# Causal attention and FFN on eight cores: score tiles in batches of three, weighted sums in their own batch's turn

**Profiler page.** How to read it: one execution, slowest core, us unless ns; L and a number is a source line. 1 busy time by engine, 2 the same in 40 slices (tenths; PEclk the granted TensorE clock), 3 DMA queues, 4 the chain that set the end, 5 groups by cost and what they waited for, 6 DMA issues and landing times.

```text
span 1299.5 us, 31096 instructions; the slowest of 8 cores (1289.9 to 1299.5 us)
## 1 busy us (share of the span) xinstructions
PE 1209.3 (93%) x12544; PEld 711.0 (55%) x12544; DVE 470.2 (36%) x949; ACT 685.5 (53%) x777; POOL 239.4 (18%) x256
## 2 busy tenths in 40 slices
PE   2788999999999999999969899999899989998997
PEld 1554675867668576776835544444344434443443
DVE  5874343243333324333336546412221222122212
ACT  4666888988888888888846621111211121112111
POOL 2022212222221213210025687200000000000000
PEclk9998999999999999999979999999999999999999
DMA  8763445535444454520032238521442144214401
GB/s 265 226 210 118 139 143 157 199 112 173 133 154 152 134 180 136 191 101 8 8 105 70 70 123 264 206 92 65 146 154 89 65 146 154 90 65 146 153 26 65
DMA packets 70668, 170.02 MB, mean 131 GB/s; under 512 B 24192, under 2 KB 24448, under 8 KB 70528
## 3 DMA queue, kind: packets, MB, share of 16 engines
q1 hardware_dynamic: 70528, 168.04, 40.3%
HBM read 136.55 MB, written 27.26 MB: 126 GB/s over the span
## 4 chain that ended last, share of the span: by engine, by line
PE 86%; DVE 7%; issue 3%; DMA 2%; ACT 1%; SPq 0%; DVEq 0%; ACTq 0%
PE ps L676 26%; PE ps L516 13%; PE ps L695 13%; PE ps L591 10%; PE ps L560 10%; PE ps L506 9%; PE ps L601 4%; DVE bst_sb L782 2%; DMA xt<-x 1%; DVE bsr L877 1%; DMA oall<-on 1%; DVE rg L865 1%; DVE x L885 1%; PE ps L611 0%; DVE on L869 0%
## 5 line engine op out<-in xcount | busy, mean ns | idle before, releaser
L738 ACT ACTIVATE pt<-ps 128x1024 bf16<-128x1024 f32 x576 | 528.9, 974 | 124.7 <-PE ps L560 113.6
L676 PE MATMUL ps<-x2t,gu 128*128 128x512 bf16 x1536 | 341.6, 384 | 12.2 <-DVE hT L963 11.8
L676 PEld LDWEIGHTS ps<-x2t,gu 128*128 128x128 bf16 x1536 | 151.2, 99 | 196.2 <-issue 22.7
L591 PEld LDWEIGHTS ps<-vg,pt 128*128 128x128 bf16 x4352 | 168.4, 98 | 64.0 <-issue 33.1
L516 PE MATMUL ps<-xatt,wsl 128*128 128x512 bf16 x768 | 196.8, 386 | 6.5 <-DVE kt L805 5.4
L759 ACT ACTIVATE sil<-ps 128x512 bf16<-128x512 f32 x96 | 57.0, 597 | 266.8 <-PE ps L676 266.7
L591 PE MATMUL ps<-vg,pt 128*128 128x65 bf16 x4352 | 185.4, 193 | 12.5 <-DVE on L869 10.1
L560 PE MATMUL ps<-qt,kt 64*128 64x256 bf16 (+1 forms) x2304 | 170.4, 267 | 2.7 <-ACT gates_sb L726 1.9
L695 PE MATMUL ps<-wd,hT 128*128 128x512 bf16 x768 | 166.4, 379 | 0.0
L963 DVE TENSOR_TENSOR hT<-sil,ps 128x512 bf16<-128x512 bf16 x96 | 65.8, 688 | 264.8 <-ACT sil L759 264.8
L506 PE MATMUL ps<-wsl,xatt 128*128 128x128 bf16 x2048 | 133.8, 219 | 0.3 <-DVE vg L811 0.2
(11 more groups left out here) (54 smaller groups left out, 555.3 us busy)
## 6 DMA issues: line engine op xcount, KB each, us to landing
gu<-gub SPq DMA_DIRECT2D x96, 512.0 KB, 3.6
xt<-x SPq DMA_DIRECT2D x32, 512.0 KB, 6.5
stage<-wqkv SPq DMA_DIRECT2D x24, 512.0 KB, 4.7
stage<-wgate SPq DMA_DIRECT2D x24, 512.0 KB, 5.5
stage<-wup SPq DMA_DIRECT2D x24, 512.0 KB, 5.8
gub<-wbf SPq DMA_DIRECT2D x48, 256.0 KB, 4.9
stage<-wdown SPq DMA_DIRECT2D x24, 512.0 KB, 5.5
rowbuf<-x SPq DMA_DIRECT2D x16, 512.0 KB, 4.2
```

The lines of the kernel that those rows point to most:

```text
L591: m = t.matmul(o_block()[:, s, h, :], pt[:, tile % 6, c0:c0 + 128], vg[:, g % 2, kb, 65 * h:65 * h + 65], start=(kb == 0 and s == 0 and h ...
L676: m = t.matmul(ps[:, 2 * (n % 2) + w, :], gu[:, n % 4, w, dc, :], x2t[:, c, dc, :], start=(dc == 0), stop=(dc == DC - 1))
L738: a.activation(out=dst, in_=src, func=AF.Exp, scale=0.125)._wait_ge(qk_ok, tile + 1).then_inc(exp_ok, 1)
```

**Starting point.**

- time, median of 3 runs: 1302.34 us
- profiled execution, its own time: 1301.05 us
- its span (slowest core; the others 1289.9 to 1299.1): 1299.5 us
- TensorE matmul busy: 1209.3 us, 93%
- ScalarE busy: 685.5 us, 53%
- of it, the 576 exponentials (L738): 528.9 us
- VectorE busy: 470.2 us, 36%
- mean granted TensorE clock: 0.98 to 0.985
- stretch 380 to 450 us: TensorE, ScalarE, VectorE busy: 69.37, 59.91, 24.15 us

**Reference program.**

```python
# x: tokens (4, 4096, 1024)
def attn(x):                      # H = 16 heads of 64, causal
    x = rmsnorm(x, norm_w)
    q = x @ Wq; k, v = split(x @ Wkv)
    sim = einsum('bhid,bhjd->bhij', q, k) * 64 ** -0.5      # causal mask
    out = einsum('bhij,bhjd->bhid', softmax(sim), v)
    out = sigmoid(x @ Wg) * out                             # one gate per head
    return out @ Wout
def ffn(x):                       # int32 weights, scale 1/127, hidden 3072
    return (silu(x @ wg.T) * (x @ wu.T)) @ wd.T
x = x + layernorm(attn(layernorm(x)))
x = x + layernorm(ffn(layernorm(x)))
```

**Patch.** SLOT_BATCHES splits the tiles of each slot into batches of three and two (27 per head pair in place of 36), and no batch crosses a slot. Projection units are spread by tiles, the parts of the output projection by the size of the batch, and the weighted sums of batch b come at the end of turn b, after the scores of b+1. VectorE normalizes a slot one batch after its end, in place of two.

```diff
-BATCHES_PER_GROUP = TILES_PER_GROUP // 2
-SLOT_END = [(j + 1) * (j + 2) // 2 - 1 for j in range(NSB)]
+SLOT_BATCHES = ((2,), (2, 2), (3, 3), (3, 3, 2), (3, 3, 2, 2), (3,) * 4, (3, 3, 3, 3, 2),
+                (3, 3, 3, 3, 2, 2))
+BATCH_SIZE = [n for sizes in SLOT_BATCHES for n in sizes]
+BATCHES_PER_GROUP = len(BATCH_SIZE)
+BATCH_START = [sum(BATCH_SIZE[:b]) for b in range(BATCHES_PER_GROUP)]
+SLOT_END = [sum(len(z) for z in SLOT_BATCHES[:j + 1]) - 1 for j in range(NSB)]
...
-UNITS_BY_BATCH = [min(2 * NPIECE, -(-2 * NPIECE * (b + 1) // BATCHES_PER_GROUP))
+UNITS_BY_BATCH = [-(-2 * NPIECE * (BATCH_START[b] + BATCH_SIZE[b]) // TILES_PER_GROUP)
                   for b in range(BATCHES_PER_GROUP)]
...
 WO_BY_BATCH = {}
-for _j, _first in enumerate((4, 8, 12, 16, 20, 24, 31)):
+_b = 0
+for _j in range(NSB - 1):
+    _b = max(_b, SLOT_END[_j] + 2)
     _parts = [(i, h, p) for i in (2 * _j, 2 * _j + 1) for h in range(2) for p in range(2)]
-    for _k in range(4):
-        WO_BY_BATCH[_first + _k] = _parts[2 * _k:2 * _k + 2]
-X2_BY_BATCH = {28: 0, 29: 1, 30: 2, 35: 3}
-STATS2_BY_BATCH = {16 + k: k for k in range(4)}
+    while _parts:
+        WO_BY_BATCH[_b] = _parts[:BATCH_SIZE[_b]]
+        _parts = _parts[BATCH_SIZE[_b]:]
+        _b += 1
+X2_BY_BATCH = {20: 0, 21: 1, 25: 2, 26: 3}
+STATS2_BY_BATCH = {12 + k: k for k in range(4)}
...
+def tiles_of(n):
+
+    g, b = divmod(n, BATCHES_PER_GROUP)
+    first = TILES_PER_GROUP * g + BATCH_START[b]
+    return range(first, first + BATCH_SIZE[b])
...
-                for k in range(2):
-                    tile = 2 * b + k
-                    j, i = SLOT_TILES[2 * nb + k]
+                for tile in tiles_of(b):
+                    j, i = SLOT_TILES[tile % TILES_PER_GROUP]
...
                         if unit == 24:
-                            t.wait_ge(x2_ok, 3)
+                            t.wait_ge(x2_ok, 2)
...
-                    elif i == 3:
+                    elif i == 2:
                         t.wait_ge(wo_ev, NWO_ATT)
...
-                if b >= 1:
-                    weighted(b - 1)
-            weighted(NBATCH - 1)
+                weighted(b)
...
-                    tile = 2 * b + k
+                    tile = tiles_of(b)[-2 + k]
...
-                v.wait_ge(pv_ok, 2 * (BATCHES_PER_GROUP * g + SLOT_END[j] + 1))
+                v.wait_ge(pv_ok, tiles_of(BATCHES_PER_GROUP * g + SLOT_END[j])[-1] + 1)
...
-                if slot_of(b - 2):
-                    chain = normalize_slot(*slot_of(b - 2), chain)
+                if slot_of(b - 1):
+                    chain = normalize_slot(*slot_of(b - 1), chain)
```

**Estimate beforehand.** TensorE was taken to set the pace in the seven projecting pairs, ScalarE close behind. 1302 - 14 + 50 + 17 + 14 + 2 = 1371 us, taken as 1360 for overlapping waits; range 1328 to 1390.

**After the run.** Slower: a run takes 5.5% more time than it did.

| | before | after |
|---|---|---|
| time, median (4 runs each, side by side) | 1301.49 us | 1373.10 us |
| ratio, with its 95% interval | | 1.0551 [1.053, 1.0572] |
| profiled execution, its own time | 1301.05 us | 1372.96 us |
| its span (slowest core) | 1299.5 us | 1371.4 us |
| TensorE matmul busy, share of the span | 1209.3 us, 93% | 1196.4 us, 87% |

The kernel became 5.5% slower with the granted clock unchanged. (One of the four runs of the kernel before was a slow one, 1374.74 us, and the ratio leaves it out.) TensorE lost six points of busy share.

The account below looks back on a forecast made before the run.

Parts of the forecast that it names:

- crossing: Projecting pairs, bank 7: TensorE stands 0.9 us for the evacuation between pieces, 8 times in 7 pairs; +50 us.
- The gain from fewer batches: Scores and weighted sums: less switching between kinds of matmul, about 0.2 us a batch, nine fewer in eight pairs; -14 us.
- The third tile's wait for its slot: Projecting pairs, after one-unit batches: third score tile waits 0.3 us for exponentials, 8 batches of 7 pairs; +17 us, perhaps less.
- The last head pair: Output projection: in 14 batches a new unit waits for bank 7, about 1 us each, +14 us; input no sooner, +2.
- the smaller waits might cover each other: Applied to the sum: 1371 us lowered to 1360, as the two smaller waits may partly cover each other.
- The way to the other side: Casts covered, ScalarE's idle 10 us in 70 shrinks by a third, kernel near 1275 us; over 2% faster: 0.05.

**Why the prediction was right, and which of its terms were off.**

The prediction gave 1360 us, 1328 to 1390, slower; the kernel took 1373.10 us, 1.0551 [1.053, 1.0572] of before.

**The main cause.** Each projection piece is two units accumulated in PSUM bank 7, and VectorE must empty the bank before the next piece begins. The new table of units lets 8 batches in each of the 7 head pairs that also project end one piece and begin the next with no other TensorE work in between; such a batch is called a crossing here. With the units of the changed kernel spread so that a batch with two units always holds one whole piece, and nothing else changed, it took 1317.15 us: 56 of the 72 us are these crossings, 1.00 us each. The reverse held too: the kernel before, still with batches of two tiles, given 28 such crossings took 1337.46 us against 1302.15; its seven projecting pairs grew by 32.9 us, 1.18 a crossing. The prediction counted the same 56 and priced each at 0.9 us, a cast of 0.69 and two hand-overs of 0.1, 50 us in all: right in kind and number, low in price. The timeline shows 1.11 us, 62 in all. The cast starts 0.27 us after the moment at which TensorE would have started its next group, takes 0.69, and TensorE starts 0.15 after it; the two hand-overs together are 0.42 us and not 0.2.

The Trainium skill, PSUM — Partial Sum Buffer, section "PSUM bank collisions raise a hardware error", asks for PSUM to be semaphore-guarded by bank and quadrant. By that rule the wait can't just be dropped; it can be covered by other work between the pieces. No run here shows a collision. That the guard costs next to nothing where other work lies between the pieces is shown: with whole pieces in a batch, TensorE waited 0.5 us for the casts of `kt` in seven pairs, where the changed kernel waited 21.5.

**The gain from fewer batches** was put at 0.2 us for a batch, 14 us over eight pairs, from the fixed part of scores and weighted sums. The timeline shows 0.21 us: three tiles take 1.62 us of scores and weighted sums and two take 1.15. In the seven pairs the steps of TensorE without their waits shrink by 12 us. The Trainium skill, TensorEngine Tiling (Array Packing), section "Key Properties", says that a change of tiling mode drains TensorE. The scores use half of the array's rows at a time and the matmuls around them all of them; the trace agrees in so far as their fixed part, with 0.76 us for three tiles and 0.55 for two, is 0.13 us. No run separates the drain from the rest of it.

**The third tile's wait for its slot** was put at 0.3 us in 56 batches, 17 us. There are three score tiles in PSUM in rotation, so the third tile of a batch needs the slot of the last tile of the batch before. After a batch with one projection unit the step from scores to projection takes 1.15 us where it takes 0.76 without the wait. Over the seven pairs these waits are 19 us in the changed kernel and 23 with whole pieces.

**Where the intended gain went.** With whole pieces, batches of three took 542.8 us over the seven pairs, and batches of two in the same order took 545.6. The steps of the two traces say why so little is left: 12 us are saved, 23 go to the third tile's wait, and the waits in all other steps fall from 26 to 13 us.

**The other waits, with the order of the weighted sums**, were not in the sum, and the prediction says nothing of what the new order does to them: this is the step that it had not thought of. Each batch's weighted sums now come in its own turn, and a slot is normalized earlier. With batches of two tiles and only this changed, the kernel took 1310.46 us, 1.0058 [1.0036, 1.008], 8 us more than before, and TensorE's waits before weighted sums (for masks, exponentials and the bank of the slot before) were 20.1 us against 12.2. In the changed kernel they are 7.0 us. So these 8 us can't be added to its account: its turns are longer, and the waits that were not in the sum fell. That the longer turns are the reason is argued; no run has batches of three in the old order.

**The last head pair** was put at 14 us for 14 evacuation waits and 2 us for an input that lands no sooner, less its share of the saving. It grew from 114.6 to 127.1 us, 12.5 us where these terms make 14. TensorE waited 14 times, 14.0 us, for VectorE's copy out of bank 7 (3 times, 3.0 us, before), and 12.9 us for transposed attention rows (9.5 before; between cores this wait differs by up to 6 us). Spreading the projection units in whole pieces left this pair at 127.1 us, so it is a loss apart from the main one. That the parts in threes cause it is read from the trace; no run put them back in twos.

**The sum and the forecast.** In the traces the seven pairs and the last add up so, in us:

| term | predicted | in the traces |
|---|---|---|
| crossings | +50 | +62 |
| third tile's wait | +17 | +19 |
| fewer batches | -14 | -12 in the seven pairs |
| all other waits of TensorE in the seven pairs | not in the sum | -11 |
| last pair | +16 | +12.5, with its share of the saving |

That is 70.5 of the measured 72. The predicted terms added to 1371 us, 2 us from the measured time, and this is in part luck: the crossings were 12 us too cheap and 11 us of waits that went away were missing. The forecast then took off 11 us, on the ground that the smaller waits might cover each other. The runs show a cover of about 4 us, between the crossings and the third tile's wait: without crossings that wait grew from 19 to 23 us, so taking away 62 us of crossings gave back 56. The last pair's loss was there in full (127.1 us with the crossings and without).

**The way to the other side**, that the casts are covered, ScalarE's idle time shrinks and the kernel ends near 1275 us, did not come: ScalarE's idle time before its exponentials grew from 124.7 to 208.0 us.

**What to carry to other kernels.**

Before work is dealt out to batches by a rounded share, write down which unit starts each batch: a batch that ends one accumulation and starts the next in the same bank pays the whole evacuation, here 1.0 to 1.2 us for a cast of 0.69, and with the same number of batches and units a table that keeps pieces whole pays none of it. On an engine that is busy 99% of a stage (69.37 of 70 us here), price a new wait at its full length, and discount it only where a row shows the overlap: here 4 us of 62 were covered. Ask also which old waits a change removes. Here they were 11 us, and the sum without them came out close because another term was too small.

**What was not expected of the hardware.**

The hand-over of a bank from TensorE to VectorE and back stopped TensorE for 1.11 us around a 0.69 us cast; 0.9 had been expected. With batches of two, moving the weighted sums into their own batch's turn cost 8 us, though in an average batch of 2.05 us both exponentials (12.09 us for 12) come in time; with batches of three the waits before weighted sums were fewer than in the kernel before, 7.0 us against 12.2.
